# Score matmuls contracted over 128 rows instead of 48 to 51, and routing weights broadcast group by group

### What is the reference?

```python
xn = _layernorm(x)
x = x + _L0_attn_ref(xn, w_qkv, w_out) + _L0_ffn_ref(xn, ...)
xn = _layernorm(x)
x = x + _L1_attn_ref(xn, ...) + _L1_ffn_ref(xn, ...)

# attention of layer 0, per head of D = 16
qk = einsum('bhqd,bhkd->bhqk', q, k) / D ** 0.5 + causal      # the scores
o = einsum('bhqk,bhkd->bhqd', softmax(qk), v)

# attention of layer 1, per head of 16
scores = einsum('bhsl,bhtl->bhst', q_lat, c) / sqrt(64)       # causal by -inf
w = softmax(scores)

# experts of layer 1
combine = sum(one_hot(topk_i, 32) * topk_w[..., None], axis=1) # (tokens, 32)
act = silu(einsum('td,edf->tef', x, wg)) * einsum('td,edf->tef', x, wu)
routed = einsum('tef,efd,te->td', act, wd, combine)
```

### Which lines change?

The key stacks are given a slot for each of the 16 heads, 128 rows tall. A head of the first eight has its keys in rows 0 to 47, one of the others in rows 64 to 111; the rows of the other head are zero. A query stack keeps two heads in one slot, and a score matmul contracts over 126 rows in the first pass and over all 128 in the second. The maxima are placed in rows 127 and 126, against rows of ones in the keys. The stacks are cleared by VectorE once at the start: those of layer 0 first, those of layer 1 after the weights are converted, since two of the four staging buffers now lie in them. The routing weights have half the room, a ring of two groups of six chunks: GpSimd issues the six DMAs of each of two groups, waits for the first alone, and issues a further group after the third and after the sixth multiplication. The table of turns is as before.

```diff
-    QK0, QK1 = 3 * HD + 3, 3 * HD + 1
+    OPEN, FULL = P - 2, P
...
-        qst1, kst1, qst2, kst2 = (sb(n, [P, HG, S], F16) for n in ("qst1", "kst1", "qst2", "kst2"))
+        qst1 = sb("qst1", [P, HG, S], F16)
+        kst1 = sb("kst1", [P, H, S], F16)
+        stacks2 = sb("stacks2", [P, HG + H, S], F16)
+        qst2, kst2 = stacks2[:, 0:HG, :], stacks2[:, HG:HG + H, :]
...
-        cb2 = sb("cb2", [P, 2 * PAIRS, S])
+        cb2 = sb("cb2", [P, PAIRS, S])
...
-        def head(t, h, r):
-
-            return t[ROWS * (h // HG):ROWS * (h // HG) + r, h % HG, :]
+        def query(t, h, r):
+
+            return t[0:r, h % HG, :]
+
+        def key(t, h, r):
+
+            return t[0:r, h, :]
...
             for i in range(2):
-                sp.dma_start(qst2[ROWS * i + 48:ROWS * i + 49, :, :].rearrange("o h (t q) -> o (h t) q", q=P),
+                sp.dma_start(qst2[FULL - 1 - i:FULL - i, :, :].rearrange("o h (t q) -> o (h t) q", q=P),
                              mt2[H * i:H * i + H, :]).then_inc(sem("max2_placed"), 16)
...
+            def broadcast(group):
+                src = one(comb_d, it).rearrange("b (a f) s -> f (b a) s", f=4)
+                for i, first, count, which in ((0, 0, 3, 0), (0, 3, 1, 1), (1, 0, 2, 1), (1, 2, 2, 2), (2, 0, 1, 2), (2, 1, 3, 3)):
+                    dst = cb2[32 * first:32 * (first + count), 6 * (group % 2):6 * (group % 2) + 6, :].rearrange("p (a i) s -> p a i s", i=3)[:, :, i, :]
+                    gp.dma_start(dst, src[which, 2 * group:2 * group + 2].partition_broadcast(32 * count)
+                                 ).then_inc(sem(f"cb2_loaded{group % 2}"), 16)
...
-                    src = one(comb_d, it).rearrange("b (a f) s -> f (b a) s", f=4)
-                    for i in range(3):
-                        for q in range(4):
-                            dst = cb2[32 * q:32 * q + 32, :, :].rearrange("p (a i) s -> p a i s", i=3)[:, :, i, :]
-                            gp.dma_start(dst, src[(4 * i + q) // 3].partition_broadcast(32)).then_inc(sem("cb2_loaded"), 16)
+                    broadcast(0)
+                    broadcast(1)
                 if kind == "gate" and n >= 2:
                     p = n - 2
-                    if p == 0:
-                        gp.wait_ge(*event("cb2_loaded", it, 16 * 12))
+                    if p % 3 == 0:
+                        gp.wait_ge(*event(f"cb2_loaded{p // 3 % 2}", it, 96 * (p // 6 + 1)))
                     gp.wait_ge(*emptied3(it, n, 0))
                     g.tensor_tensor(gc2[:, p % 2, :], gs2[:, p % 2, :],
-                                    cb2[:, 2 * p:2 * p + 2, :].rearrange("p a s -> p (a s)"), ALU.mult).then_inc(sem("gc2_made"), 1)
+                                    cb2[:, 2 * (p % 6):2 * (p % 6) + 2, :].rearrange("p a s -> p (a s)"), ALU.mult).then_inc(sem("gc2_made"), 1)
+                    if p in (2, 5):
+                        gp.wait_ge(*event("gc2_made", it, p + 1))
+                        broadcast(p // 3 + 2)
...
+            for x in (kst1, qst1):
+                v.memset(x[:, :, :].rearrange("p h s -> p (h s)").bitcast(F32), 0.0).then_inc(sem("stacks1_cleared"), 1)
...
             run(None, dve1(dve, 0), convert(), None, dve0(dve, 1))
+            dve.wait_ge(*event("stage_free", None, len(pieces)))
+            v.memset(stack2f, 0.0).then_inc(sem("stacks2_cleared"), 1)
...
-                    mm(two(bk)[:, j, :], head(qst1, h, QK0 - 1)[:, P * j:P * j + P], head(kst1, h, QK0 - 1), start=j == 0, stop=False,
+                    mm(two(bk)[:, j, :], query(qst1, h, OPEN)[:, P * j:P * j + P], key(kst1, h, OPEN), start=j == 0, stop=False,
                        skip_group_check=True)
...
-                        mm(ring2[u % 2][:, at:at + S - P * j], head(kst2, h, QK1)[:, P * j:P * j + P],
-                           head(qst2, h, QK1)[:, P * j:S], start=j == 0, stop=False, skip_group_check=True)
+                        mm(ring2[u % 2][:, at:at + S - P * j], key(kst2, h, FULL)[:, P * j:P * j + P],
+                           query(qst2, h, FULL)[:, P * j:S], start=j == 0, stop=False, skip_group_check=True)
...
+            pe.wait_ge(*event("rows2_placed", None, 32))
             run(pe2(pe, 0), pe1(pe, 1), None, pe3(pe, 0, first_units), pe0(pe, 2))
```

More of the change, by code:

```diff
@@ L234, in program @@
         NST = 4
-        stage = [cb2[:, 6 * i:6 * i + 6, :].rearrange("p a b -> p (a b)") for i in range(NST)]
+        stack2f = stacks2[:, :, :].rearrange("p h s -> p (h s)").bitcast(F32)
+        stage = [cb2[:, 6 * i:6 * i + 6, :].rearrange("p a b -> p (a b)") for i in range(2)] + [
+            stack2f[:, 6 * S * i:6 * S * i + 6 * S] for i in range(2)]
         NSLOT = 8
@@ L465, in sp1 @@
             for i in range(2):
-                sp.dma_start(qst1[ROWS * i + 50:ROWS * i + 51, :, :].rearrange("o h (j q) -> o (h j) q", q=P),
+                sp.dma_start(qst1[FULL - 1 - i:FULL - i, :, :].rearrange("o h (j q) -> o (h j) q", q=P),
                              mt1[H * i:H * i + H, :]).then_inc(sem("max1_placed"), 16)
@@ L499, in sp2 @@
                     for i in range(2):
-                        sp.dma_start(st[ROWS * i + gr * HD:ROWS * i + (gr + 1) * HD, :, :],
+                        hs = HG * i if first else 0
+                        sp.dma_start(st[ROWS * i + gr * HD:ROWS * i + (gr + 1) * HD, hs:hs + HG, :],
                                      one(part2_d, it)[:, first + which].rearrange("b (c d) s -> d (b c) s", d=HD)[:, HG * i:HG * i + HG, :]
@@ L545, in piece @@
                 if i == len(pieces) - 4:
-                    sp.wait_ge(*event("rows_placed", None, 192))
+                    sp.wait_ge(*event("rows_placed", None, 128))
                 sp.dma_start(staged(i, n, dst[0]), src).then_inc(sem(f"staged{i % NST}"), 16)
@@ L596, in _ @@
             sp.wait_ge(*event("rows_made", None, 10))
-            for dst, row, i in ((kst1, 50, 0), (kst1, 48, 1), (kst1, 49, 2), (qst1, 48, 3), (qst1, 49, 4), (kst2, 48, 0)):
-                for r in (row, ROWS + row):
-                    sp.dma_start(dst[r:r + 1, :, :].rearrange("r c s -> r (c s)"), row_tile(i)).then_inc(sem("rows_placed"), 16)
+            sp.wait_ge(*event("stacks1_cleared", None, 2))
+            for dst, row, h, i in ((kst1, FULL - 1, 0, 0), (kst1, FULL - 2, HG, 0), (kst1, 48, 0, 1), (kst1, 48, HG, 1),
+                                   (kst1, 49, 0, 2), (kst1, 49, HG, 2), (qst1, 48, 0, 3), (qst1, 49, 0, 4)):
+                sp.dma_start(dst[row:row + 1, h:h + HG, :].rearrange("r c s -> r (c s)"), row_tile(i)).then_inc(sem("rows_placed"), 16)
             run(None, None, None, None, front)
@@ L604, in _ @@
             run(None, sp1(sp, 0), convert(), None, sp0(sp, 1))
+            sp.wait_ge(*event("stacks2_cleared", None, 1))
+            for i in range(2):
+                sp.dma_start(kst2[FULL - 1 - i:FULL - i, HG * i:HG * i + HG, :].rearrange("r c s -> r (c s)"),
+                             kst1[FULL - 1 - i:FULL - i, HG * i:HG * i + HG, :].rearrange("r c s -> r (c s)")).then_inc(sem("rows2_placed"), 16)
             run(sp2(sp, 0), sp1(sp, 1), None, sp3(sp, 0, first_units), sp0(sp, 2))
@@ L992, in dve1 @@
                         rows = slice(ROWS * i, ROWS * i + 3 * HD)
-                        o = st[rows, :, P * j:P * j + P].bitcast(F32).rearrange("p h (c r) -> p h c r", c=C)
+                        h = HG * i if n else 0
+                        o = st[rows, h:h + HG, P * j:P * j + P].bitcast(F32).rearrange("p h (c r) -> p h c r", c=C)
                         ins = v.tensor_copy(o, land1[n][rows, :, :].bitcast(F32).rearrange("p c (h j r) -> p j h c r", h=HG, j=2)[:, j])
@@ L1406, in pe1 @@
                 for j in range(T):
-                    mm(two(bk)[:, j, :], head(kst1, h, QK0)[:, P * j:P * j + P], head(qst1, h, QK0), start=j == 0, stop=False,
+                    mm(two(bk)[:, j, :], key(kst1, h, FULL)[:, P * j:P * j + P], query(qst1, h, FULL), start=j == 0, stop=False,
                        skip_group_check=True)
@@ L1494, in pe2 @@
                 for j in range(T):
-                    mm(bk[:, P * j:P * j + P * (j + 1)], head(qst2, h, 3 * HD)[:, P * j:P * j + P],
-                       head(kst2, h, 3 * HD)[:, 0:P * (j + 1)], start=j == 0, stop=False, skip_group_check=True)
+                    mm(bk[:, P * j:P * j + P * (j + 1)], query(qst2, h, OPEN)[:, P * j:P * j + P],
+                       key(kst2, h, OPEN)[:, 0:P * (j + 1)], start=j == 0, stop=False, skip_group_check=True)
                 mm(bk[:, 0:3 * P].rearrange("p (c n) -> p c n", n=P)[:, 0:3:2, :], identb[:, :],
@@ L1656, in _ @@
             pe.wait_ge(*event("codes_kept", None, NCODE))
-            pe.wait_ge(*event("rows_placed", None, 192))
+            pe.wait_ge(*event("rows_placed", None, 128))
             run(None, pe1(pe, 0), convert(), None, pe0(pe, 1))
```

### Where does the old version spend its time?

One profiled execution on the slowest core, in us unless ns is written; L12 is line 12 of the kernel. 1 busy time (PEld: TensorE's weight loads), 2 busy tenths in 40 slices (PEclk: granted clock), 3 DMA queues, 4 the chain that ended last, 5 costly groups with the idle time before them and its releaser, 6 DMA issues.

```text
span 2283.5 us, 47852 instructions
## 1 busy us (share of the span) xinstructions
PE 1969.4 (86%) x16112; PEld 1298.2 (57%) x16112; DVE 1104.0 (48%) x2561; ACT 864.6 (38%) x1624; POOL 738.3 (32%) x796
## 2 busy tenths in 40 slices
PE   3464899998989999898898999998998989998978
PEld 1232475665647565565746566564756556574747
DVE  3544455462645445373645537273554536363422
ACT  2341433434343343435343343534343343533322
POOL 2000233333424333333423333342433333342425
PEclk7566899989989899999999899998999999999979
DMA  4612321313232231413231141313232141322130
GB/s 111 146 42 60 62 50 44 84 36 86 45 67 54 57 66 37 95 36 82 50 71 41 42 94 37 89 42 67 56 68 53 37 93 37 79 57 63 30 70 5
DMA packets 320767, 139.28 MB, mean 61 GB/s; under 512 B 225040, under 2 KB 306000, under 8 KB 320592
## 3 DMA queue, kind: packets, MB, share of 16 engines
q1 hardware_dynamic: 305232, 86.24, 16.0%
q0 software_dynamic: 15360, 50.34, 10.7%
HBM read 102.12 MB, written 29.88 MB: 58 GB/s over the span
## 4 chain that ended last, share of the span: by engine, by line
issue 48%; POOL 18%; PE 14%; DMA 8%; DVE 5%; SPq 3%; ACT 3%; POOLq 1%; DVEq 0%; ACTq 0%
POOL h2l L681 7%; POOL gs L675 6%; DMA cb<-comb_d 6%; PE s3r L1287 3%; POOL cb L669 3%; PE s2acc L1284 2%; POOL h1p L626 1%; SPq L539 1%; PE s2r L1287 1%; PE s2r L1495 1%; DVE th L1172 1%; SPq L500 1%; POOL va L649 1%; PE s2r L1497 1%; PE s1acc L1390 1%
## 5 line engine op out<-in xcount | busy, mean ns | idle before, releaser
L675 POOL TENSOR_TENSOR gs<-gs,cb 128x512 f32<-128x512 f32 x192 | 243.4, 1268 | 471.9 <-DVE gs L1177 285.1
L681 POOL TENSOR_TENSOR h2l<-th,h2h 128x512 f16<-128x512 f32 (+1 forms) x224 | 246.8, 1102 | 377.6 <-ACT h2h L871 377.6
L871 ACT CAST h2h<-th 128x512 f16<-128x512 f32 (+1 forms) x224 | 131.4, 587 | 499.4 <-DVE th L1172 482.1
L1287 PE MATMUL s3r<-xe,xg 128*128 128x256 f16 x2304 | 284.3, 273 | 21.1 <-issue 21.1
L1287 PE MATMUL s3r<-xe,xu 128*128 128x256 f16 x2304 | 285.0, 274 | 9.4 <-DVE th L1172 9.4
L1284 PE MATMUL s2acc<-xd,h2h 128*128 128x256 f16 x1536 | 280.3, 285 | 3.8 <-POOL h2l L681 3.5
L1177 DVE SCALAR_TENSOR_TENSOR gs<-th,s3r 128x512 f32<-128x512 f32 (+1 forms) x224 | 145.1, 648 | 266.8 <-ACT th L875 266.8
L1287 PEld LDWEIGHTS s3r<-xe,xg 128*128 128x128 f16 x2304 | 223.1, 98 | 57.5 <-issue 31.8
L1287 PEld LDWEIGHTS s3r<-xe,xu 128*128 128x128 f16 x2304 | 223.8, 98 | 42.0 <-DVE th L1172 10.0
L1172 DVE TENSOR_TENSOR th<-s3r,gs 128x512 f32<-128x512 f32 x192 | 132.6, 691 | 235.7 <-POOL gs L675 193.4
L875 ACT ACTIVATE th<-s3r 128x512 f32<-128x512 f32 (+1 forms) x224 | 126.6, 565 | 302.8 <-PE s3r L1287 302.1
(11 more groups left out here) (268 smaller groups left out, 3225.3 us busy)
## 6 DMA issues: line engine op xcount, KB each, us to landing
cb<-comb_d POOLq DMA_DIRECT2D x192, 256.0 KB, 8.0
part_d<-part SPq DMA_DIRECT2D x32, 512.0 KB, 3.3
va<-v_d SPq DMA_DIRECT2D x512, 8.0 KB
land<-part_d SPq DMA_DIRECT2D x96, 64.0 KB, 2.6
part<-part_d SPq DMA_DIRECT2D x96, 64.0 KB, 2.6
qst<-part_d SPq DMA_DIRECT2D x96, 64.0 KB, 2.3
kst<-part_d SPq DMA_DIRECT2D x96, 64.0 KB, 2.3
x<-in_L_attn_x SPq DMA_DIRECT2D x16, 256.0 KB, 2.8
```

What stands on the lines that cost most here:

```text
L675: g.tensor_tensor(gc2[:, p % 2, :], gs2[:, p % 2, :], cb2[:, 2 * p:2 * p + 2, :].rearrange("p a s -> p (a s)"), ALU.mult).then_inc(sem("gc ...
L681: g.tensor_tensor(h2l[0:m, n % 2, 0:w], th2[0:m, n % 2, 0:w], h2h[0:m, n % 2, 0:w], ALU.subtract).then_inc(sem("h2l_made"), 1)
L871: s.copy(h2h[0:m, n % 2, 0:w], th2[0:m, n % 2, 0:w]).then_inc(sem("h2h_made"), 1)
L1287: ins = nc.tensor.matmul(bk, lhs[i][k], rhs[j][k], start=first, stop=last)
```

### What were the times without the change?

| what | value |
|---|---|
| median of 3 runs | 2285.42 us (2282.18 to 2289.64) |
| the profiled execution, and its span | 2285.18 us, 2283.5 us |
| TensorE matmul (PE) busy | 1969.4 us, 86% |
| TensorE weight load (PEld) busy | 1298.2 us, 57% |
| VectorE (DVE) busy | 1104.0 us, 48% |
| ScalarE (ACT) busy | 864.6 us, 38% |
| GpSimd (POOL) busy | 738.3 us, 32% |
| DMA of the routing weights: issue on GpSimd | 192 issues, 111.4 us in all |
| TensorE clock granted, mean | 0.907 of full speed |

### What happened to the run time?

The edit saved 5.0% of the run time.

The kernel after takes 2169.38 us (median of 4 runs, 2164.65 to 2175.3), against 2283.8 us for the kernel before on the same chip: a ratio of 0.9498, 95% interval 0.9465 to 0.9532.

A forecast was written before the change was run, and what follows sets the result against it. TensorE was taken to bound the kernel where the change acts. Terms of 9 to 10 us a step, about 8 after fixed order, give 128 us over 16 steps, less 6 at the start: 2165 us, range 2100 to 2245.

The forecast's parts named there:

- The clock: First score pass of layer 1: matmuls over 126 to 128 rows keep TensorE at 2.4 GHz, worth 4 to 5 us a step.
- The changes of row count: About 48 score groups a step: equal rows remove 0.2 us each, 10 us, counted as 3 us because VectorE and ScalarE pace many.
- The broadcast: First routing multiplication, ending a 7.7 us wait: half the bytes in front gives back perhaps 3 us, 2 us net a step.
- The two later groups: DMA issues on GpSimd among the experts: about 3 us each, taking back some of the broadcast's gain.
- The start: Clearing and placing rows at the start of the kernel: a cost of 6 us.
- the feared slower case: Zero rows bring no clock, second-pass pairs stop sharing the array, late broadcasts cost about 2 us a step: 2315 us; slower 0.08.

### Why was the prediction right?

The forecast was 2165 us, with a range of 2100 to 2245, and the kernel takes 2169.38 us, a ratio of 0.9498 (0.9465 to 0.9532). The main cause of the measured gain is that no score matmul stays within half of the 128 rows any more: with the contraction over 128 rows put alone into the kernel before, it takes 2199.9 us, 90 us of the 114; with only the two first score passes of the kernel after (those that find the maxima, one in each layer) put back to 48 and 50 rows, it takes 2248.23 us, 77 us lost. Two effects make up these 77 us: the time lost at each change between matmuls of few and of many rows, and the clock.

The trace shows them apart. A step is split here into the first score pass of layer 1, from its first score matmul to its last, and the rest; the two right columns are the mean granted clock in that pass and in the 10 us behind it. Means over items 2 to 15, us:

| kernel | first pass | rest of the step | clock in the pass | clock behind it |
|---|---|---|---|---|
| before | 14.6 | 115.2 | 0.89 | 0.64 |
| after | 11.9 | 112.0 | 1.00 | 1.00 |
| after, only the changes put back (2200.17 us) | 13.6 | 111.6 | 1.00 | 1.00 |
| after, first passes on up to 64 rows, no changes inside (2200.56 us) | 12.1 | 113.0 | 0.95 | 0.74 |
| after, first passes on 48 and 50 rows, with the changes (2248.23 us) | 14.3 | 113.8 | 0.91 | 0.64 |

The changes lengthen the pass by 1.7 us, and not the rest; half rows lower the clock and lengthen mainly the rest.

**The clock.** The forecast said that matmuls over 126 to 128 rows would keep the clock at 2.4 GHz in the first score pass of layer 1, worth 4 to 5 us a step, with VectorE as the floor. The clock is kept, but the slow stretch was placed wrongly: before, the fall comes at the end of the pass and most of the slow time lies behind it (0.89 and 0.64 in the table). The loop, the 15 steps from the first to the last of these passes, goes from 0.94 to 0.99, and in the pass VectorE is now the floor, busy 9.55 us of 10. The step was right in its direction and loose in its reason. It is not the number of rows as such: with the first passes over 66 rows the clock is 0.98 in the loop and the time 2178.84 us, much like with 126. In these runs the dividing line lies between 50 and 66 rows. And it is not the changes between row counts: full rows with the same changes put in keep 0.98 in the loop, while groups that stay on up to 64 rows, with no change inside, fall to 0.95. The size was too high: half rows cost 45 us where the changes are there as well (2200.17 to 2248.23 us), 2.8 us a step. Summed over the trace, the loop has 219 us at 1.2 GHz before and 51 us after, so at most half of 168 us, 84 us, could be gained there; not all is waited for.

**The changes of row count.** The forecast said that 0.1 us is lost at each change between matmuls of 48 to 50 and of 128 rows, and counted 3 us a step for 48 groups after what VectorE and ScalarE hide. The extra is gone after (0.11 us to the next start where it was 0.20). With full rows and only the changes put back, by one small matmul over 48 rows ahead of each of 32 score groups a step, the kernel takes 2200.17 us: 32 us, 2 us a step. That is the size foreseen. The Trainium skill, "TensorEngine Tiling (Array Packing)", section "Key Properties", says that changing the tiling mode, not just the tile, drains the engine. The trace agrees: 0.09 to 0.1 us at each change between up to 64 rows and more, none between 66 and 128, none between 48 and 64.

So 32 us for the changes and 45 us for half rows on top of them make the 77. Half rows without changes inside cost 33 us (2200.56 us), but there two heads also share the array, so that this is no measure of the clock alone.

**The broadcast.** The forecast gave it 2 us a step net. Alone it takes the kernel to 2269.9 us, 18 us, 1.1 us a step; the broadcast together with the 128-row contraction gains 25 us more than that contraction alone (2199.9 us), 1.5 us a step. The forecast took the wait for the data from a step with 7.7 us; in 13 of the 16 steps it is about 12 us. The first multiplication follows the first issue after 11.3 us in the median, where it was 19.5 us, and no longer waits for the data. The two later groups were put at 3 us each on GpSimd and take 3.6 us. Why 8 us less on GpSimd are worth so little a step was not tried apart.

**The start.** The forecast added 6 us for clearing the stacks and placing rows, and that term was too large. TensorE does wait 13.8 us, once, for the rows of ones of layer 1. But before, it waits 8.6 us ahead of the same matmul for VectorE, and a wait of 6.6 us soon behind it shrinks to 2.1 us, so TensorE's waits there grow by under 1 us in all. The stretch up to the first score matmul of layer 1 is 7.7 us shorter (223.8 to 216.1 us); TensorE is already 7 us ahead when that wait begins, most of it gained between the first and the last score matmul of layer 0 of the first item. The end, which the forecast had not told apart, is 11.7 us shorter, at a clock of 0.95 in place of 0.80; with the broadcast alone it is 5.9 us shorter.

**The sum.** The loop gained 6.2 us a step, where the forecast had 8, so 15 steps gave 27 us less than foreseen. The start and the end gave 19.4 us, where the forecast, with 8 us for the sixteenth step and a loss of 6, had 2. The two errors go against each other, so the nearness of 2165 to 2169 is partly luck; the range did not need it. In the feared slower case zero rows bring no clock, and the two heads of a pair in the second pass of layer 1 no longer run at once in the two halves of the array. The zero rows brought the clock. The sharing was lost, but with the second passes alone over 128 rows, beside the broadcast, the kernel goes from 2269.9 to 2248.23 us, 20 us by the ratios, so the loss was outweighed.

What stays open: whether exactly 64 rows already count as half was tried for the mask matmuls alone; and what the slow clock would cost with neither changes nor two heads at once.

### What carries over to other kernels?

Where short contractions are mixed with full ones in one stream, look at the distance between starts at the seam and at the granted clock: here a pair of matmuls on 48 rows took 0.18 us to the next start and one on 126 rows 0.17, so padding to more than 64 rows cost TensorE no time, and it gave back both the 0.1 us at each change and the clock. A clock that falls while the engine shows no gap is a sign to look at how many rows its matmuls use, not only at waits. Splitting a broadcast so that the first use waits for less is worth doing, but count the added issues on the engine that makes them.

### What did the runs show of the hardware that was not expected?

- A contraction over 66 rows behaves like one over 126 in starts (0.11 us ahead of it, 0.17 for the pair) and in the clock (0.98 in the loop), while one over 48 to 50 rows does not (0.20, 0.27, 0.94).
- TensorE had a granted clock of 0.50 in a window where it showed no idle time at all (5.00 busy of 5, with 48 and 50 rows), and 1.00 in the same stage of the kernel after, where it was idle 2.9 us of 10 (126 and 128 rows).
- Two matmuls on different halves of the rows start 0.01 us apart (989.58 and 989.59). The Trainium skill, "TensorE: Matmul & The Clock Gate", section "Part 3: Packing small matmuls — row/col tiling", tells of such matmuls running at once, and the trace agrees. Here that gain was smaller than what the half rows cost: the kernel with these pairs took 2200.56 us, the one with 126 rows in their place 2169.38 us.
